# Fewer stores and more loads on the way of k through HBM in global attention

## The chip, the cores and the metric

The kernel runs on one core of a Trainium2 chip. The metric is device time in microseconds (us) of one execution. A profiled execution carries a trace: what every engine did, when each DMA was issued and when it landed, and the clock that TensorE was granted, as a share of 2.4 GHz.

## The reference

The input x has 16 sequences of 512 tokens with 128 features. Six steps each add to x: a mixture of experts, a causal attention, the mixture again, a two-layer local attention block, a rotary attention, and the local block again. The change is in the two global attentions. Each has 16 heads of 8 features and lets a token look at the whole sequence (the causal one at the tokens up to itself). Cut to what matters:

```python
# rotary (L1_attn)
qkv = (x @ w_qkv).reshape(B, L, 3, H, D).transpose(2, 0, 3, 1, 4)
q, k, v = (qkv[0], qkv[1], qkv[2])
q = _apply_rope(q, cos, sin)
k = _apply_rope(k, cos, sin)
attn = jnp.einsum('bhqd,bhkd->bhqk', q, k) * scale
attn = jax.nn.softmax(attn, axis=-1)
out = jnp.einsum('bhqk,bhkd->bhqd', attn, v)
# causal (L0_attn): the same without rope, with a causal mask and a softmax that clips its input
```

## The kernel before, in words

The stages run one after the other ("moe", "causal", "moe", "local", "rotary", "local"). The class `GlobalAttention` emits both global attentions; each goes over the 16 sequences in a software pipeline of 32 slots per sequence (`modulo_pipeline`), so while one sequence is in its softmax, the next one is having its q, k and v made. Each engine has its own program with a fixed order; semaphores (`Signal`) tie the engines together.

The scores are multiplied in bfloat16, with q and k each cut into three bfloat16 parts (`SPLIT = 3`) that add up to the float32 value: ScalarE writes part i into `parts` (`move_part`, L1639), GpSimd subtracts it from what is left (`subtract_part`). A part of one tensor is 128 partitions (feature times head) of 512 tokens, 128 KB. The nine products of a part of q with a part of k are done in one matmul of 72 rows (9 pairs of parts times 8 features): each block of 8 rows of `q_rows` meets the block of `k_rows` in the same partitions. That needs another layout, with one feature per partition and heads and tokens along it, and every part several times. SP builds it through HBM in `spread`:

- it waits for a part and stores it to `held` in HBM (L1349); for q three stores, for k five: the parts 0, 1, 2, and then 0 and 1 once more (`K_STORES`);
- it waits until all stores have landed, and issues three loads of 24 rows of 16 KB each, 384 KB, into the partitions 0 to 23, 24 to 47 and 48 to 71 of `rep` (L1355). For q each load reads the parts 0, 1, 2. For k load a starts at part a of the five that are stored, so that the loads read the parts (0, 1, 2), (1, 2, 0) and (2, 0, 1).

SP does this for q (x = 0) and some slots later for k (x = 1), and nothing else in these stages. The three loads of q are thus issued just before the stores of k, on the same queue.

TensorE waits for both at the first score matmul of a sequence (`a_scores`, a == 0, the matmul of L1838). VectorE takes the row maxima from these scores (L1548). A second set of score matmuls (`b_scores`, L1868) has 75 rows, with the negated maxima as three more rows, which ScalarE sends by a small DMA (L1680); ScalarE takes the exponent (L1702), and TensorE multiplies with v (L1886). TensorE keeps one order: score matmuls of the next sequence stand between the b scores and the products with v of the current one, so that a wait at the first of them stops all of it. ScalarE, before it writes part 0 of a sequence, waits for the loads of the sequence before (`spread_x`, in `move_part`).

Of the kernel before, what the change touches and what calls it, by code (L numbers as in the profile page):

```python
# [15 lines left out]
BF16 = mybir.dt.bfloat16  # L16
# [5 lines left out]
NSEQ, SEQ, DIM = 16, 512, 128  # L22
# [3 lines left out]
HEADS, HD = 16, 8  # L26
# [1163 lines left out]
SPLIT = 3  # L1190
PAIR_ROWS = SPLIT * SPLIT * HD
ROWS = PAIR_ROWS + SPLIT
GROUPS = HEADS // 4
Q_STORES = [0, 1, 2]
K_STORES = [0, 1, 2, 0, 1]
PANE = 32
STEPS = 8
SLOTS = GROUPS * STEPS
# [3 lines left out]
class GlobalAttention:  # L1202
# [10 lines left out]
    def __init__(self, ctx, nc, kind):  # L1213
        sig = lambda n, per, unit=1: Signal(ctx, nc, f"{kind}_{n}", per, unit)
        self.kind, self.causal = kind, kind == "causal"
        self.norm = Norm(ctx, nc, kind + "_norm")
        self.xs_ready = sig("xs_ready", 1)
        self.hT_ps = sig("hT_in_psum", 1)
        self.hT_ready = sig("hT_ready", 1)
        self.made = sig("qkv_in_psum", 3 if self.causal else 5)  # L1220
        self.qk_ready = sig("qk_ready", 2)
        self.v_ready = sig("v_ready", 1)
        self.part = sig("part_ready", 6)
        self.rest = sig("rest_ready", 4)
        self.stored_q = sig("stored_q", len(Q_STORES), 16)
        self.stored_k = sig("stored_k", len(K_STORES), 16)
        self.spread_q = sig("spread_q", SPLIT, 16)
        self.spread_k = sig("spread_k", SPLIT, 16)
        self.a_scores = sig("a_scores", GROUPS * ATOPS)
        self.top = sig("top", GROUPS * ATOPS)  # L1230
        self.top_step = sig("top_step", GROUPS * 5)
        self.mT_ps = sig("mT_in_psum", GROUPS)
        self.mT_ready = sig("mT_ready", GROUPS)
        self.m_spread = sig("m_spread", GROUPS, 16)
        self.b_scores = sig("b_scores", 2 * SLOTS)
        self.probs = sig("probs", 2 * SLOTS)
        self.pv = sig("pv", 4 * GROUPS)
        self.oT_ready = sig("oT_ready", GROUPS)
        self.o_ps = sig("o_in_psum", NB)

        self.out_step = sig("out_step", NB * 11 - 2 if self.causal else NB)
        self.on_ready = sig("on_ready", NB)
        self.onT_ps = sig("onT_in_psum", 1)
        self.onT_ready = sig("onT_ready", 1)
        self.proj = sig("proj_ready", 1)
        self.moved = sig("result_stored", 1)
        self.setup = ctx.enter_context(nc.semaphore(kind + "_setup"))
        if self.causal:
            self.tops_clipped = sig("tops_clipped", GROUPS)
            self.floor_ps = sig("floor_in_psum", HEADS)  # L1250
            self.floor = sig("floor_ready", HEADS)
            self.clipped = sig("clipped", 2 * SLOTS)
            self.o_moved = sig("o_moved", NB)
            self.vsum_ps = sig("vsum_in_psum", 1)
            self.vsum_ready = sig("vsum_ready", 1)
            self.vsum_step = sig("vsum_step", 3)
            self.away_ready = sig("away_ready", 1)
            self.tables_made = ctx.enter_context(nc.semaphore(kind + "_tables_made"))
        else:
            self.turn = sig("turn_step", 4)  # L1260
            self.biased = sig("biased", 1)

    def emit(self, nc, run, X, W):
        assert run == 0
        n, first, causal, kind = self.norm, 0, self.causal, self.kind
        wq, wproj = W[kind + "_wqkv"], W[kind + "_wproj"]
        with ExitStack() as ctx:
# [11 lines left out]
            rest = sb("rest", [P, SEQ])  # L1279
            parts = sb("parts", [P, 2, SPLIT, SEQ], BF16)  # L1280
            rep = {x: sb(x + "_rows", [ROWS + 1, 2, HEADS, SEQ], BF16) for x in "qk"}
            held = {x: nc.dram_tensor(f"{kind}_{x}_held", [len(stores) * HD, HEADS, SEQ], BF16).ap()
                    for x, stores in (("q", Q_STORES), ("k", K_STORES))}
            vs = sb("vs", [P, 2, NB, HEADS, PANE])
            tops = sb("tops", [P, 2, NB, HEADS])
            toprest = sb("toprest", [P, NB, 4])
# [48 lines left out]
            @block.sync  # L1335
            def _(sp):
                for s in (self.stored_q, self.stored_k, self.spread_q, self.spread_k):
                    sp.sem_inc(s.sem, s.credit())
                sp.wait_ge(self.setup, 1)

                def spread(g, par, x):

                    name, stores = (("q", Q_STORES), ("k", K_STORES))[x]
                    stored, spread_x = ((self.stored_q, self.spread_q), (self.stored_k, self.spread_k))[x]

                    for n0, i in enumerate(stores):
                        if n0 < SPLIT:
                            sp.wait_ge(self.part.sem, self.part.at(g, 3 * x + i + 1))
                        sp.dma_start(held[name][n0 * HD:(n0 + 1) * HD, :, :], parts[:, x, i, :])\  # L1349
                            .then_inc(stored.sem, 16)  # L1350
                    sp.wait_ge(stored.sem, stored.at(g, len(stores)))
                    rows = SPLIT * HD
                    for a in range(SPLIT):
                        r = HD * a if x else 0
                        sp.dma_start(rep[name][a * rows:(a + 1) * rows, par, :, :], held[name][r:r + rows, :, :])\  # L1355
                            .then_inc(spread_x.sem, 16)

                def body(g, par, there):
                    for s in range(SLOTS):
                        for x in range(2):  # L1360
                            for d, _ in in_slot(s, PARTS[x] + 2):
                                if d in there:
                                    spread(g + d, later(d, par), x)

                modulo_pipeline(sp, first, body)
# [412 lines left out]
            def _(pe):  # L1778
# [49 lines left out]
                def a_scores(g, par, a):  # L1828

                    gr, b, j = a // ATOPS, a % ATOPS // 4, a % 4  # L1830
                    h = 4 * gr + j
                    if a == 0:
                        pe.wait_ge(self.spread_q.sem, self.spread_q.at(g, SPLIT))
                        pe.wait_ge(self.spread_k.sem, self.spread_k.at(g, SPLIT))
                    bank = a_bank[a % 3]
                    pe.wait_ge(self.top.sem, self.top.at(g, before(a, GROUPS * ATOPS)))
                    keys = P * (b + 1) if causal else SEQ
                    ins = pe.matmul(bank[:, 0:keys], rep["q"][0:PAIR_ROWS, par, h, b * P:(b + 1) * P],  # L1838
                                    rep["k"][0:PAIR_ROWS, par, h, 0:keys], start=True, stop=not causal)
                    if causal:  # L1840
                        ins = pe.matmul(bank[:, keys - P:keys], W["ident16"], diag[:, 0, :], start=False, stop=True)  # L1841
                    ins.then_inc(self.a_scores.sem, 1)
# [395 lines left out]
```

## Time and profile before

| What | us |
|---|---|
| three runs, median | 9135.37 |
| three runs, lowest and highest | 9135.05 and 9164.59 |
| the profiled execution | 9140.56 |
| its span, first to last instruction | 9138.8 |
| TensorE busy in it | 8080.1 |

The engines in the profile: PE is TensorE (PEld its weight loads), DVE is VectorE, ACT ScalarE, POOL GpSimd, SP the engine that issues most DMAs; a q behind the name (SPq) means the engine's instruction queue, where DMAs are issued and waits are kept. A row of a timeline gives the start, the duration, the engine, the line, the operation and, in brackets, the idle time before it with what ended it. "x3" is a count of rows merged into one. In a row of stretches the DMA share is the mean busy share of 16 DMA engines and GB/s what they moved; both count a packet, with its whole duration, in the stretch in which it starts, so that in a very short stretch the two of them give the number and the duration of the packets that started there.

### The profile page before, as it was taken

To read this page: it belongs to the slowest core of one execution; us is meant where nothing else is said; L and a number is where in the kernel's file an instruction comes from. 1 tells how busy PE (TensorE), PEld (TensorE's weight loads), DVE (VectorE), ACT (ScalarE), POOL (GpSimd) and SP (SyncE) were. 2 spreads that over 40 slices of the span, in tenths; PEclk is the share of its full clock that TensorE was granted. 3 is DMA by queue.
4 is the path that set the end of the run, shared out by engine and by line. 5 is a ranking of instruction groups with operands and counts; after the bars stand their busy time and mean duration, and the time that the engine had idled before them with its cause. 6 is when DMAs were issued, how large, how long until landed. Compare 5 with 4: busy or idle time off the path is not lost. (4 is left out here: it accounts for less than half of the span.)

```text
span 9138.8 us, 158437 instructions
## 1 busy us (share of the span) xinstructions
PE 8080.1 (88%) x43712; PEld 4614.8 (50%) x43712; DVE 5600.6 (61%) x13785; ACT 4153.8 (45%) x9832; POOL 3155.7 (35%) x3564
## 2 busy tenths in 40 slices
PE   8999677777699989999899986888888999899997
PEld 4555344444355546665566653222224666556664
DVE  3444577777444447776577755666665777567764
ACT  1121255555311116665366641555555566356662
POOL 0000244444300006665266632111113666256660
PEclk9999787777899999999999987888898999999998
DMA  1000121121000000000000001211120000000001
GB/s 32 0 0 0 33 47 41 38 47 47 13 0 0 0 20 1 1 1 4 16 1 0 0 10 32 46 47 47 47 47 21 1 1 1 16 4 1 1 1 37
DMA packets 130692, 160.47 MB, mean 18 GB/s; under 512 B 75743, under 2 KB 120490, under 8 KB 124714
## 3 DMA queue, kind: packets, MB, share of 16 engines
q1 hardware_dynamic: 128042, 151.15, 6.7%
q8 instruction: 216, 3.54, 0.2%
q14 instruction: 514, 4.21, 0.2%
q10 hardware_dynamic: 1920, 1.57, 0.1%
HBM read 96.60 MB, written 37.75 MB: 15 GB/s over the span
## 5 line engine op out<-in xcount | busy, mean ns | idle before, releaser
L996 ACT ACTIVATE loc_probs_s<-loc_s,loc_biases,loc_rn 128x192 f32<-128x192 f32 x2048 | 1029.3, 511 | 588.8 <-DVE loc_biases L893 543.0
L792 POOL TENSOR_TENSOR loc_probs_s<-loc_probs_s,loc_rs 128x384 f32<-128x384 f32 x1024 | 858.4, 838 | 740.9 <-DVE loc_rs L898 740.4
L1548 DVE TENSOR_REDUCE rotary_tops<-rotary_a 128x1 f32<-128x512 f32 x1024 | 654.4, 684 | 386.1 <-PE rotary_a L1838 384.0
L1108 PE MATMUL loc_s<-loc_kT,loc_qT 64*128 64x192 f32 (+1 forms) x4096 | 887.9, 337 | 0.0
L1108 PEld LDWEIGHTS loc_s<-loc_kT,loc_qT 64*128 64x128 f32 x4096 | 611.5, 187 | 384.1 <-issue 384.1
L773 POOL TENSOR_TENSOR loc_rn<-loc_ss,common_minus_half 128x16 f32<-128x16 f32 x256 | 748.3, 2923 | 165.0 <-DVE loc_ss L853 101.9
L905 DVE COPY loc_pT<-loc_p 128x384 f32<-128x384 f32 (+1 forms) x512 | 267.8, 523 | 779.7 <-PE loc_p L1121 635.1
L1702 ACT ACTIVATE rotary_pT<-rotary_b 128x512 f32<-128x512 f32 x1024 | 545.4, 605 | 337.7 <-PE rotary_b L1868 328.2
L259 DVE TENSOR_TENSOR moe_h<-moe_sg,moe_u 128x512 f32<-128x512 f32 x448 | 305.1, 686 | 630.5 <-ACT moe_sg L319 630.5
L319 ACT ACTIVATE moe_sg<-moe_g 128x512 f32<-128x512 f32 x448 | 264.9, 597 | 923.4 <-PE moe_u L365 923.1
L1548 DVE TENSOR_REDUCE causal_tops<-causal_a 128x1 f32<-128x128 f32 (+3 forms) x1024 | 466.7, 485 | 342.8 <-PE causal_a L1841 339.7
L886 DVE TENSOR_REDUCE loc_tops<-loc_s 128x2 f32<-128x384 f32 x1024 | 563.9, 551 | 147.3 <-PE loc_s L1108 98.2
L1119 PE MATMUL loc_p<-common_ident,loc_probs_s 128*128 128x128 f32 x2048 | 619.9, 323 | 10.2 <-ACT loc_pT L957 4.0
L123 POOL TENSOR_TENSOR moe_norm_rstd<-moe_norm_veps,common_minus_half 128x4 f32<-128x4 f32 x32 | 32.2, 1007 | 1723.1 <-DVE moe_norm_veps L106 1723.1
L1838 PE MATMUL rotary_a<-rotary_k_rows,rotary_q_rows 72*128 72x512 bf16 x1024 | 436.3, 427 | 156.6 <-DMA rotary_k_rows<-rotary_k_held 96.2
L381 PE MATMUL moe_d<-stage_wdt,moe_h 64*128 64x128 f32 x2304 | 559.1, 323 | 0.0
L379 PE MATMUL moe_d<-stage_wdm,moe_h 128*128 128x128 f32 x2304 | 549.2, 320 | 0.0
L363 PE MATMUL moe_g<-moe_hTs,stage_wup 128*128 128x512 f32 (+1 forms) x896 | 505.3, 647 | 25.7 <-DVE moe_h L259 25.7
L1068 PE MATMUL loc_qk<-stage_wqkv,loc_hTs 128*128 128x512 f32 x1024 | 495.8, 607 | 16.6 <-DVE loc_t L872 11.2
L271 DVE SCALAR_TENSOR_TENSOR moe_acc<-moe_d,moe_comb,moe_acc 128x128 f32<-128x128 f32 x896 | 252.2, 344 | 407.0 <-PE moe_d L381 398.6
L1698 ACT ACTIVATE causal_pT<-causal_pT 128x512 f32<-128x512 f32 (+3 forms) x1024 | 417.2, 461 | 169.1 <-DVE causal_pT L1564 141.0
L1868 PE MATMUL rotary_b<-rotary_q_rows,rotary_k_rows 75*128 75x512 bf16 x1024 | 427.8, 420 | 69.4 <-ACT rotary_pT L1702 58.6
(262 smaller groups left out, 17715.0 us busy)
## 6 DMA issues: line engine op xcount, KB each, us to landing
causal_q_rows<-causal_q_held SPq DMA_DIRECT2D x48, 384.0 KB
causal_k_rows<-causal_k_held SPq DMA_DIRECT2D x48, 384.0 KB
rotary_q_rows<-rotary_q_held SPq DMA_DIRECT2D x48, 384.0 KB
rotary_k_rows<-rotary_k_held SPq DMA_DIRECT2D x48, 384.0 KB
causal_k_held<-causal_parts SPq DMA_DIRECT2D x80, 128.0 KB, 3.2
rotary_k_held<-rotary_parts SPq DMA_DIRECT2D x80, 128.0 KB, 5.2
ffn_shifted<-stage_Y SPq DMA_DIRECT2D x64, 128.0 KB
ffn_shifted<-stage_Y SPq DMA_DIRECT2D x64, 127.0 KB
```

The source lines that it names most:

```text
L363: pe.matmul(gate_bank[u % 2][0:m, :], W["wup"][:, col:col + m], hT[:, par, :], start=True, stop=True)
L379: pe.matmul(o, h[:, q % 2, j, b * P:(b + 1) * P], W["wdm"][:, e, :], start=True, stop=False)
L381: ins = pe.matmul(o, h[r:r + TAIL, q % 2, tail, b * P:(b + 1) * P], W["wdt"][r:r + TAIL, q, :], start=False, stop=True)
L773: pl.tensor_tensor(rn[:, t, :], ss[:, :], W["minus_half"][:, 0:2 * LH], ALU.pow)\
L792: pl.tensor_tensor(p_, p_, rs[:, k, :].unsqueeze(2).broadcast_to([P, 2, BAND]), ALU.mult)\
L886: v.tensor_reduce(top[:, k, :], s3, AX.X, ALU.max, negate=True).then_inc(self.top.sem, 1)
L996: act.activation(probs[:, k % 8, j, H:2 * P], s_bank[k % 2][:, j * BAND:(j + 1) * BAND], ACT.Exp, bias=bias[:, k, j:j + 1], scale=rn[:, k ...
L1068: ins = pe.matmul(qk_bank[:, part], hT[:, par, t * P:(t + 1) * P], wqkv[:, part], start=True, stop=True)
L1108: ins = pe.matmul(bank[:, j * BAND + skip:(j + 1) * BAND], qT[rows, t % 2, h // 2, :], kT[rows, h // 2, t * P - WINDOW + skip:(t + 1) * P] ...
L1119: ins = pe.transpose(o[:, 0:P], probs[:, k % 8, j, P:2 * P], W["ident"])
L1548: v.tensor_reduce(tops[:, par, b, h:h + 1], a_bank[a % 3][:, 0:keys], AX.X, ALU.max, negate=True).then_inc(self.top.sem, 1)
L1702: act.activation(p_, b_bank[(2 * s + i) % 3][:, :], ACT.Exp).then_inc(self.probs.sem, 1)
```

## The change

k goes to HBM once per part, three stores as for q. The loads are written as a list of (first block of 8 rows in SBUF, first part in HBM, number of parts). For k that gives five: the parts (0, 1, 2) to block 0, (1, 2) to block 3, (0) to block 5, (2) to block 6 and (0, 1) to block 7; 24, 16, 8, 8 and 16 rows. What lands in `k_rows` is the same. For q the list gives the three loads as they were. The semaphores count accordingly: three for the stores of k, five for its loads, and TensorE waits for all five.

```diff
-Q_STORES = [0, 1, 2]
-K_STORES = [0, 1, 2, 0, 1]
+Q_LOADS = [(0, 0, 3), (3, 0, 3), (6, 0, 3)]
+K_LOADS = [(0, 0, 3), (3, 1, 2), (5, 0, 1), (6, 2, 1), (7, 0, 2)]
...
-        self.stored_k = sig("stored_k", len(K_STORES), 16)
+        self.stored_k = sig("stored_k", SPLIT, 16)
...
-        self.spread_k = sig("spread_k", SPLIT, 16)
+        self.spread_k = sig("spread_k", len(K_LOADS), 16)
...
-                    for n0, i in enumerate(stores):
-                        if n0 < SPLIT:
-                            sp.wait_ge(self.part.sem, self.part.at(g, 3 * x + i + 1))
-                        sp.dma_start(held[name][n0 * HD:(n0 + 1) * HD, :, :], parts[:, x, i, :])\
+                    for i in range(SPLIT):
+                        sp.wait_ge(self.part.sem, self.part.at(g, 3 * x + i + 1))
+                        sp.dma_start(held[name][i * HD:(i + 1) * HD, :, :], parts[:, x, i, :])\
                             .then_inc(stored.sem, 16)
-                    sp.wait_ge(stored.sem, stored.at(g, len(stores)))
-                    rows = SPLIT * HD
-                    for a in range(SPLIT):
-                        r = HD * a if x else 0
-                        sp.dma_start(rep[name][a * rows:(a + 1) * rows, par, :, :], held[name][r:r + rows, :, :])\
-                            .then_inc(spread_x.sem, 16)
+                    sp.wait_ge(stored.sem, stored.at(g, SPLIT))
+                    for to, i, count in loads:
+                        sp.dma_start(rep[name][to * HD:(to + count) * HD, par, :, :],
+                                     held[name][i * HD:(i + count) * HD, :, :]).then_inc(spread_x.sem, 16)
...
-                        pe.wait_ge(self.spread_k.sem, self.spread_k.at(g, SPLIT))
+                        pe.wait_ge(self.spread_k.sem, self.spread_k.at(g, len(K_LOADS)))
```

## Rows read from the trace of the kernel before

**Rows 1.** The page, its first lines: span, and busy time by engine

```profile
span 9138.8 us, 158437 instructions
PE 8080.1 (88%) x43712; PEld 4614.8 (50%) x43712; DVE 5600.6 (61%) x13785; ACT 4153.8 (45%) x9832; POOL 3155.7 (35%) x3564
```

**Rows 2.** Who waited for L1355; then PE's waits (us, times, longest)

```profile
  PE rotary_a L1838: 120.7, 16
  PE causal_a L1838: 88.4, 16
...
PE rotary_a L1838 <- DMA rotary_k_rows<-rotary_k_held: 96.2, 15, 9.3
PE causal_a L1838 <- DMA causal_k_rows<-causal_k_held: 65.7, 15, 5.8
```

**Rows 3.** Timeline of a rotary sequence: start us, us, engine, line, operation, [idle]

```profile
6023.14 1.13 SPq L1355 DMA_DIRECT2D rotary_q_rows<-rotary_q_held  x3
6024.38 5.26 SPq L1349 DMA_DIRECT2D rotary_k_held<-rotary_parts  x5
...
6027.70 0.62 ACT L1639 ACTIVATE rotary_parts<-rotary_rest 128x512 bf16<-128x512 f32 x1
...
6033.83 1.45 SPq L1355 DMA_DIRECT2D rotary_k_rows<-rotary_k_held  x3
...
6043.41 0.60 PE L1838 MATMUL rotary_a<-rotary_k_rows,rotary_q_rows 72*128 72x512 bf16 x1 [4.86 <-DMA rotary_k_rows<-rotary_k_held]
...
6093.95 6.18 SPq L1349 DMA_DIRECT2D rotary_q_held<-rotary_parts  x3
```

**Rows 4.** Stretches: busy us (PE, PEld, DVE, ACT, POOL), clock, DMA share, GB/s

```profile
6039.40:6042.80 3.40, 0.00 (x0) 0.00 (x0) 0.00 (x0) 0.00 (x0) 1.26 (x1) 0.83 0.48 101
6043.00:6048.00 5.00, 4.59 (x15) 1.08 (x16) 1.65 (x3) 1.19 (x2) 0.00 (x0) 0.50 0.02 3
```

**Rows 5.** The same view, around one store of a part of q

```profile
6018.20:6018.80 0.60, 0.60 (x5) 0.20 (x2) 0.52 (x1) 0.22 (x1) 0.49 (x1) 1.00 0.64 219
```

**Rows 6.** SP's issues by line: duration ns min/median/max, first, last start

```profile
L1355 SPq DMA_DIRECT2D rotary_k_rows<-rotary_k_held x48: 315/359/695, 5662.2 to 6820.0; - x48
...
L1349 SPq DMA_DIRECT2D causal_q_held<-causal_parts x48: 319/342/348, 1034.0 to 2258.5; - x48
```

**Rows 7.** SP's own waits over the run: us, times, longest

```profile
SPq L1355 <- DMA rotary_k_held<-rotary_parts: 75.7, 16, 7.4
SPq L1355 <- DMA causal_k_held<-causal_parts: 37.8, 16, 6.8
SPq L1355 <- DMA causal_q_held<-causal_parts: 26.7, 16, 2.4
SPq L1355 <- DMA rotary_q_held<-rotary_parts: 20.5, 16, 1.4
```

**Rows 8.** DMA issues: count, KB each, median us to landing

```profile
causal_k_held<-causal_parts SPq DMA_DIRECT2D x80, 128.0 KB, 3.2
rotary_k_held<-rotary_parts SPq DMA_DIRECT2D x80, 128.0 KB, 5.2
...
causal_q_held<-causal_parts SPq DMA_DIRECT2D x48, 128.0 KB, 1.7
```

**Rows 9.** Stretches: loads of k rows, and a 128-partition load (5595)

```profile
6035.20:6035.30 0.10, 0.10 (x2) 0.00 (x0) 0.10 (x2) 0.00 (x0) 0.00 (x0) 1.00 0.77 328
6036.00:6041.00 5.00, 1.94 (x13) 1.18 (x10) 2.38 (x4) 2.56 (x5) 2.36 (x6) 1.00 0.80 170
6041.00:6041.50 0.50, 0.00 (x0) 0.00 (x0) 0.00 (x0) 0.00 (x0) 0.00 (x0) 1.00 0.15 33
...
5595.00:5596.00 1.00, 0.00 (x0) 0.00 (x0) 0.00 (x0) 0.00 (x0) 0.00 (x0) 0.50 0.94 380
...
1187.50:1192.00 4.50, 2.15 (x14) 0.95 (x12) 4.45 (x9) 3.25 (x8) 3.78 (x10) 0.92 0.76 157
```

More of the change, by code:

```diff
@@ L1224, in __init__ @@
         self.rest = sig("rest_ready", 4)
-        self.stored_q = sig("stored_q", len(Q_STORES), 16)
-        self.stored_k = sig("stored_k", len(K_STORES), 16)
+        self.stored_q = sig("stored_q", SPLIT, 16)
+        self.stored_k = sig("stored_k", SPLIT, 16)
         self.spread_q = sig("spread_q", SPLIT, 16)
-        self.spread_k = sig("spread_k", SPLIT, 16)
+        self.spread_k = sig("spread_k", len(K_LOADS), 16)
         self.a_scores = sig("a_scores", GROUPS * ATOPS)
@@ L1281, in emit @@
             rep = {x: sb(x + "_rows", [ROWS + 1, 2, HEADS, SEQ], BF16) for x in "qk"}
-            held = {x: nc.dram_tensor(f"{kind}_{x}_held", [len(stores) * HD, HEADS, SEQ], BF16).ap()
-                    for x, stores in (("q", Q_STORES), ("k", K_STORES))}
+            held = {x: nc.dram_tensor(f"{kind}_{x}_held", [SPLIT * HD, HEADS, SEQ], BF16).ap() for x in "qk"}
             vs = sb("vs", [P, 2, NB, HEADS, PANE])
@@ L1341, in spread @@
                 def spread(g, par, x):
-                    name, stores = (("q", Q_STORES), ("k", K_STORES))[x]
+                    name, loads = (("q", Q_LOADS), ("k", K_LOADS))[x]
                     stored, spread_x = ((self.stored_q, self.spread_q), (self.stored_k, self.spread_k))[x]
-                    for n0, i in enumerate(stores):
-                        if n0 < SPLIT:
-                            sp.wait_ge(self.part.sem, self.part.at(g, 3 * x + i + 1))
-                        sp.dma_start(held[name][n0 * HD:(n0 + 1) * HD, :, :], parts[:, x, i, :])\
+                    for i in range(SPLIT):
+                        sp.wait_ge(self.part.sem, self.part.at(g, 3 * x + i + 1))
+                        sp.dma_start(held[name][i * HD:(i + 1) * HD, :, :], parts[:, x, i, :])\
                             .then_inc(stored.sem, 16)
-                    sp.wait_ge(stored.sem, stored.at(g, len(stores)))
-                    rows = SPLIT * HD
-                    for a in range(SPLIT):
-                        r = HD * a if x else 0
-                        sp.dma_start(rep[name][a * rows:(a + 1) * rows, par, :, :], held[name][r:r + rows, :, :])\
-                            .then_inc(spread_x.sem, 16)
+                    sp.wait_ge(stored.sem, stored.at(g, SPLIT))
+                    for to, i, count in loads:
+                        sp.dma_start(rep[name][to * HD:(to + count) * HD, par, :, :],
+                                     held[name][i * HD:(i + count) * HD, :, :]).then_inc(spread_x.sem, 16)
                 def body(g, par, there):
```

## Prediction

> **What bounds the kernel now.** I read the page first: TensorE is busy 88% of the span of 9138.8 us, so whatever stops TensorE shows in the time [rows 1]. Then I asked who waits for the line that loads the rows (L1355). In the two global attention stages the first score matmul of every sequence waits for the k rows: 120.7 us over the 16 sequences of the rotary stage and 88.4 us in the causal stage; without the first sequence of a stage, which has no work beside it, 96.2 us over 15 (6.4 us each) and 65.7 us over 15 (4.4 us each) [rows 2]. The timeline of one rotary sequence shows the chain: the third part of k is written by ScalarE at 6027.70, the five stores of k are issued from 6024.38 on, their landing lets SP issue the three loads at 6033.83, and TensorE starts at 6043.41 after 4.86 us of idle [rows 3]. From 6039.4 to 6042.8 TensorE, VectorE and ScalarE all show 0.00 us and GpSimd 1.26 us, which is the last work of another sequence; so nothing covers this wait, and what moves the landing of k moves the rest of the stage one for one [rows 4]. In the 5 us after the stall the granted clock is 0.50, which is 1.2 GHz [rows 4]; the stall is long enough for that already, so I price no change of it.
>
> So two pieces of the chain are touched, once per sequence, 32 times in all: from ScalarE's last part to the landing of the stores, and from there to the landing of the loads.
>
> **The stores: two fewer (a gain).** Both dropped stores are issued after the third part, so they lie on the chain. One store alone: in the window around it 219 GB/s for 0.6 us is 131 KB, and a busy share of 0.64 of 16 engines for 0.6 us is 0.38 us on each engine [rows 5]. Two of them cost at least 0.77 us, where all five queue up behind the loads of q, which are issued just before (6023.14) and use the same queue [rows 3]. The other end: the two issues at 0.34 us each [rows 6], and SP's wait for the landing falls from that of k to that of q. In the causal stage that is (37.8 - 26.7)/16 = 0.7 us, together 1.4 us; in the rotary stage (75.7 - 20.5)/16 = 3.5 us [rows 7], but most of this is the q load that runs ahead in the queue, and the change leaves it there. The landing medians, 5.2 and 3.2 us for k against 1.7 us for q, say the same [rows 8]. I take 0.77 us in the rotary and 1.1 us in the causal stage, nearest to the row of the store itself: 16 x 0.77 + 16 x 1.1 = 30 us gained.
>
> **The loads: five instead of three, the same bytes (a loss).** Bytes: three loads of 384 KB, now loads of 384, 256, 128, 128 and 256 KB. At the rates of the two stages, 170 and 157 GB/s with a busy share of 0.80 and 0.76 of the engines, 1,179,648 bytes take 6.9 and 7.5 us; I use 7.2 us, 2.4 us a load [rows 9]. A row is 16 KB in one partition and travels as one packet: a window with two such starts (328 GB/s x 0.1 us = 33 KB) has 0.77 x 16 x 0.1 / 2 = 0.62 us for each, 26.6 GB/s; in the steady stretch an engine moves 170/(0.80 x 16) = 13.3 GB/s, 1.23 us a row [rows 9]. About 12 engines are busy, so 72 rows are six rounds of 1.2 us.
>
> Why half speed? Not the engines and not HBM: a load into 128 partitions runs at 380/(0.94 x 16) = 25 GB/s for each engine. Nor a cap on the total alone: the one row that starts in the last half microsecond (33 GB/s x 0.5 us) takes 0.15 x 16 x 0.5 = 1.2 us although the others run out beside it and nothing starts behind [rows 9]. What is left is the block of neighbouring rows in SBUF (or their source) that is moved at one time: 24 rows give some 160 GB/s, while 128 rows give over twice that. A load of 8 rows is 8 packets, so it can occupy at most 8 engines, and all of them then work in 8 neighbouring rows, where now only every second row of 24 is moved at a time.
>
> The trace has no load of 8 or 16 rows, so bounds. Upper end: the rate belongs to the block, 160/24 = 6.7 GB/s a row. Then 8 rows get 53 GB/s, 16 rows 107, and every load takes 2.4 us whatever its size; one behind the other five take 12.0 us, +4.8 us. Lower end: an engine that has a row in each of the five loads carries 2 + 1 + 1 + 1 + 1 = six rows, as now, and at 1.2 us each that is 7.2 us, +0. Below that only if the packets were spread better, which is a rival. Between: the first load stays at 2 x 1.2 us; the four single rows cost 2.4 us where four neighbours move in step and 1.2 us where two do. The engines start a load together and the rows of now keep 1.2 us to the end instead of drifting to the 0.62 us that a lone one has, so I stay a little above the middle: 1.9 us. 2.4 + 4 x 1.9 = 10.0 us, +2.8 us. 32 x 2.8 = 90 us lost.
>
> **What costs nothing.** Two issues more on SP for the loads: x48 with a median of 0.36 us [rows 6], so the fifth is issued about 0.7 us later than the third is now; each engine has two rows of the first load before it (2.4 us), which hides it; without that cover 0.7 us a sequence, 23 us. SP has nothing queued behind them: after the k loads its next issue is at 6093.95 [rows 3]. ScalarE waits for the k loads of the sequence before when it writes the first part, some 60 us after they landed. TensorE's wait now counts five landings instead of three and is otherwise the same; behind it stand all score matmuls and, through them, VectorE and ScalarE, as now. The q path keeps its three stores and three loads.
>
> **The sum.** 90 - 30 = +60 us. Against the profiled execution, 9140.6 us, that is 9201; it lies 0.06% above the median of the runs, 9135.4, to which I refer the forecast: 9195 us.
>
> **The rivals.**
> Forecast, the block limits and the engines are partly in step: single rows of 1.55 to 2.2 us, so 1.4 to 4.0 us more a load phase, net 45 - 30 = +15 to 128 - 30 = +98: 9150 to 9233. For it: the half rate of a row in a load of 24 rows beside the full rate into 128 partitions [rows 9].
> Rival 0, the block limits and the engines stay in step: every load takes 2.4 us, +4.8 us a sequence, 154 - 30 = +124 us, 9259. For it: the rows of now keep their 1.2 us to the end; against it: the loads of 16 rows put engines to work that the loads of 8 leave alone, so that some run ahead, and a lone row takes 0.62 us [rows 9]. By the Trainium skill, "SBUF — State Buffer", section "Door 1: The DMA port swizzle", four neighbouring partitions share one of 16 ports of about 27 GB/s; 24 rows reach six ports, 163 GB/s, with which the trace's 157 and 170 agree; 8 rows reach two ports, 54 GB/s, which no row here shows, and that speaks against this change.
> Rival 1, on the other side, the load phase keeps its length: if half speed is a fixed price of a 16 KB row in one partition, or a cap of about 165 GB/s on the queue, then six rows are six rows and only the stores count: -30 us, 9105. For it: bytes, the longest engine's six rows and the queue are the same. Against it: the two rows that took 0.62 us, and the last one that still took 1.2 us [rows 9]. It decides where the five loads take under 0.94 us more than the three (30/32): below that the change is no loss.
> Rival 2, better spread: 72 rows on 16 engines instead of 12 are 4.5 rounds instead of six; 1.2 us a sequence less, 38 + 30 = 68 us gained, 9067. Against it: two loads of 8 rows hold at most 8 engines each, and nothing shows that they would be other engines than those of the first load. By the Trainium skill, "DMA: Bandwidth & Descriptors", section "Why a DMA increments its semaphore by 16 and not by 1", a load takes the largest divisor of its rows up to 16 and the lowest-numbered engines; the trace's 0.76 and 0.80 of 16 for 24 rows agree with 12, and no row numbers the engines.
> Rival 3, the change does not save what it says: if the landing of the stores is set by the q loads alone, the two dropped stores give nothing and the loss is bare: 9225.
>
> **How the numbers follow.** Forecast 0.55, rival 0 0.15, rival 1 0.20, rival 2 0.05, rival 3 0.05. A difference below 0.5% (45.7 us, lines at 9090 and 9181) is about what a measurement of this kernel cannot tell from no change. Of the forecast's 0.55 somewhat over a third lies below 9181: 0.20 same, 0.35 slower. Rivals 0 and 3 are slower, rival 1 is same but for 0.01, rival 2 faster. So faster 0.06, same 0.39, slower 0.55. The range takes in the forecast's 9150 to 9233, rival 3, half of rival 0 and most of rival 1: 9098 to 9260. The forecast's own range stands above because cases of both signs hold much of the chance.
>
> **What would show it.** In the profile after: the landing median of the k stores falls below 5.2 and 3.2 us and SP's wait for them by about 0.4 to 0.8 us; the stretch from SP's first k load to the first score matmul grows from 9.6 us by about 2.8 us; in it the rate falls from 160 to 170 GB/s towards 118 (1,179,648 bytes in 10 us), and single rows take 1.9 us and more. TensorE's wait for the k rows grows from 209 to about 270 us. If that stretch stays at 9.6 us, rival 1 is right; if it shrinks to 8.5, rival 2. I would be wrong, too, if the longer stall changed how long the clock stays at 0.50.

## The result, and the profile after

The changed kernel takes 9230.47 us (median; 9228.89 to 9241.12) against 9135.21 us for the kernel before, run beside it: a ratio of 1.0099, 95% interval 1.0077 to 1.0121, some 95 us slower. The forecast was 9195 us, also slower, so the sign and the mechanism can be followed, while a third of the loss was not foreseen.

The profiled execution of after has a span of 9239.3 us, 100.5 us more than before [rows 1]. First its span and busy time by engine, from the page:

```profile
span 9239.3 us, 158409 instructions
PE 8094.8 (88%) x43712; PEld 4616.2 (50%) x43712; DVE 5604.4 (61%) x13785; ACT 4158.5 (45%) x9832; POOL 3155.8 (34%) x3564
```

No engine has more instructions, and TensorE is busy 15 us longer. The loss is waiting, for the most part. Who waited for the loads (L1351 now), and PE's own waits (us, times, longest):

```profile
  PE rotary_a L1834: 173.3, 16
  PE causal_a L1834: 138.0, 16
...
PE rotary_a L1834 <- DMA rotary_k_rows<-rotary_k_held: 145.1, 15, 13.1
PE causal_a L1834 <- DMA causal_k_rows<-causal_k_held: 110.8, 15, 9.0
```

Together 311.3 us instead of 209.1 [rows 2]: 102 us more, about the whole loss. The same rotary sequence as in [rows 3] on the timeline of after:

```profile
6097.74 1.13 SPq L1351 DMA_DIRECT2D rotary_q_rows<-rotary_q_held  x3
...
6098.98 4.29 SPq L1347 DMA_DIRECT2D rotary_k_held<-rotary_parts  x3
...
6102.30 0.62 ACT L1635 ACTIVATE rotary_parts<-rotary_rest 128x512 bf16<-128x512 f32 x1
...
6108.13 1.76 SPq L1351 DMA_DIRECT2D rotary_k_rows<-rotary_k_held  x5
...
6123.11 0.60 PE L1834 MATMUL rotary_a<-rotary_k_rows,rotary_q_rows 72*128 72x512 bf16 x1 [9.96 <-DMA rotary_k_rows<-rotary_k_held]
```

From q's first load to k's first load there are 10.39 us instead of 10.69, and from k's first load to the first score matmul 14.98 us instead of 9.58; TensorE idles 9.96 us instead of 4.86. Inside the loads (stretches, the columns of [rows 4]):

```profile
6112.20:6119.50 7.30, 0.94 (x9) 0.75 (x7) 0.78 (x2) 1.00 (x3) 2.37 (x6) 0.78 0.76 92
...
6118.00:6120.00 2.00, 0.00 (x0) 0.00 (x0) 0.00 (x0) 0.00 (x0) 0.00 (x0) 0.50 0.52 66
...
6121.50:6126.50 5.00, 3.39 (x12) 0.70 (x12) 1.38 (x2) 1.19 (x2) 0.00 (x0) 0.50 0.01 3
```

The DMA engines are about as busy as before (0.76 of 16 for 0.80), but move 92 GB/s instead of 170 [rows 9]: 92/(0.76 x 16) = 7.6 GB/s an engine instead of 13.3. All compute engines stand still at the end of it, and the clock is at 0.50 before the wait ends and behind it, as it was behind the shorter wait of before [rows 4].

For all 16 sequences I take three lengths from the records of the DMA packets, as means: the **load phase** (start of the first 16 KB row of k to the end of the last), the **chain** (SP's first load issue of q to the end of the last row of k), and the length of a **stage** (its first to its last matmul; for each kernel below, causal first, rotary second). The columns are those of [rows 4]; the granted clock is the third number from the end. Before, then after:

```profile
1029.00:2419.00 1390.00, 1039.64 (x7488) 575.31 (x7487) 946.45 (x2370) 768.88 (x1681) 572.29 (x1183) 0.78 0.17 41
5632.00:6918.00 1286.00, 1038.32 (x5120) 347.30 (x5120) 779.63 (x1475) 685.72 (x1297) 219.38 (x446) 0.85 0.19 44
```

```profile
1028.00:2460.00 1432.00, 1047.46 (x7488) 578.12 (x7488) 948.23 (x2372) 768.39 (x1681) 572.29 (x1183) 0.76 0.20 37
5675.00:7022.00 1347.00, 1046.47 (x5120) 347.44 (x5120) 780.96 (x1475) 687.30 (x1297) 219.33 (x446) 0.83 0.21 39
```

Causal is 42 us longer and rotary 61 us: 103 us, where the spans differ by 100.5; the other stages together give or take a few us. A stage length here is that of one execution: in e5 below the rotary stage is 27 us shorter than before while the ratio is 1.0010, so a rotary difference of that size says little by itself. All kernels of this study in one table (us, causal / rotary; the ratio is to the kernel before, run beside each):

| Kernel | load phase of k | chain | stage | ratio, 95% interval |
|---|---|---|---|---|
| before | 8.6 / 8.5 | 20.9 / 20.7 | 1390 / 1286 | 1 |
| after | 12.3 / 12.1 | 23.8 / 23.6 | 1432 / 1347 | 1.0099, 1.0077 to 1.0121 |
| e4, five loads alone | 11.8 / 12.4 | 23.7 / 24.5 | 1435 / 1352 | 1.0131, 1.0110 to 1.0152 |
| e9, three stores alone | 8.4 / 8.1 | 19.8 / 19.4 | 1394 / 1278 | 0.9999, 0.9985 to 1.0013 |
| e5, five loads of 24 rows | 8.2 / 8.1 | 20.1 / 19.8 | 1397 / 1259 | 1.0010, 0.9995 to 1.0026 |
| e1, before with rows apart | 6.6 / 6.6 | 19.0 / 18.5 | 1389 / 1258 | 0.9985, 0.9970 to 0.9999 |
| e2, after with rows apart | 8.1 / 7.9 | 19.7 / 19.0 | 1390 / 1251 | 0.9977, 0.9963 to 0.9992 |
| e3, copies, three engines | 15.5 / 15.5 | 27.7 / 27.9 | 1482 / 1382 | 1.0186, 1.0159 to 1.0212 |
| e6, the same, rows apart | 15.6 / 15.5 | 27.4 / 26.9 | 1478 / 1376 | 1.0179, 1.0161 to 1.0197 |
| e7, copies, eight engines | 8.7 / 8.6 | 22.1 / 22.3 | 1395 / 1304 | 1.0048, 1.0036 to 1.0061 |
| e8, the same, rows apart | 6.8 / 7.0 | 18.9 / 18.9 | 1390 / 1245 | 0.9972, 0.9961 to 0.9984 |
| e10, before, division later | 8.3 / 8.2 | 20.6 / 20.1 | 1372 / 1279 | 0.9975, 0.9960 to 0.9990 |
| e11, e2 with division later | 8.1 / 8.0 | 19.8 / 19.1 | 1362 / 1251 | 0.9945, 0.9924 to 0.9966 |

The mean chain is 2.9 us longer in after: the loads give +3.6, the stores -0.7, and 32 x 2.9 = 93 us is about the loss that was measured.

### The profile page after: what moved, and what is told of

The parts are those of the page before. It is cut to its first block and busy times, and to the rows that moved or that the text cites. A ratio compares the mean times of both kernels' runs of the same rounds, so it can differ in the third digit from the quotient of the medians.

```text
span 9239.3 us, 158409 instructions
## 1 busy us (share of the span) xinstructions
PE 8094.8 (88%) x43712; PEld 4616.2 (50%) x43712; DVE 5604.4 (61%) x13785; ACT 4158.5 (45%) x9832; POOL 3155.8 (34%) x3564
## 5 line engine op out<-in xcount | busy, mean ns | idle before, releaser
L1068 PE MATMUL loc_qk<-stage_wqkv,loc_hTs 128*128 128x512 f32 x1024 | 496.9, 609 | 15.9 <-DVE loc_t L872 10.5
```

The costliest lines, as they stand in the source:

```text
L1068: ins = pe.matmul(qk_bank[:, part], hT[:, par, t * P:(t + 1) * P], wqkv[:, part], start=True, stop=True)
```

## The experiments

The theory: neighbouring partitions limit a load, so that 8 rows in 8 neighbouring partitions move hardly faster as 8 packets than one packet alone does elsewhere, and the chain from q's loads to k's last row sets the stage. The rivals: the number of loads, the queue or a cap on the total sets the load phase; the stores give more or nothing; HBM is the limit.

**Taking the change apart: the loads alone (e4), the stores alone (e9).** e4 keeps the five stores and has after's five loads:

```diff
-Q_STORES = [0, 1, 2]
-K_STORES = [0, 1, 2, 0, 1]
+Q_LOADS = [(0, 0, 3), (3, 0, 3), (6, 0, 3)]
+K_LOADS = [(0, 0, 3), (3, 1, 2), (5, 0, 1), (6, 2, 1), (7, 0, 2)]
...
+                    if x:
+                        for i in range(2):
+                            sp.dma_start(held[name][(SPLIT + i) * HD:(SPLIT + i + 1) * HD, :, :], parts[:, x, i, :])\
+                                .then_inc(stored.sem, 16)
```

> Half of the change: all five stores of k as before, but the five loads of the change (they read the first three parts; the two extra stores are made and not read). Theory: the load phase grows by 3.6 us a sequence as in the changed kernel, without the gain of the stores: 32 x 3.6 = 115 us, 9250 us. If the stores gain nothing: 9230 us, as the changed kernel.

Measured: 1.0131, 120 us slower; the load phase is that of after. PE's waits:

```profile
PE rotary_a L1838 <- DMA rotary_k_rows<-rotary_k_held: 157.0, 15, 13.5
PE causal_a L1838 <- DMA causal_k_rows<-causal_k_held: 119.5, 15, 10.8
```

So the loads alone make the loss, and against e4 the two dropped stores take off 0.0032, some 29 us, though with an uncertainty as large. e9, from after, has three stores and three loads:

```diff
-K_LOADS = [(0, 0, 3), (3, 1, 2), (5, 0, 1), (6, 2, 1), (7, 0, 2)]
+K_LOADS = [(0, 0, 3), (3, 0, 3), (6, 0, 3)]
```

> The store side alone: three stores of k as after, and three loads of 24 rows in the old partitions, which read the parts 0, 1, 2 each time, as q's loads do. Left out: k's rows are not turned by one part from load to load, so the scores hold only three of the nine pairs of parts, three times each; the work of every engine and every DMA is otherwise that of the kernel before without its two stores. Theory: SP's first k load is issued 0.5 to 0.7 us earlier (after against before shows 0.7, and against the five loads behind five stores 0.5), load phase 8.5 us as before or 7.8 as q's: in rotary 16 x 0.7 = 11 us, in causal 0 to 11 us, since gains there have gone into the wait for GpSimd: ratio 0.9975 to 0.999. Rival, two stores are worth what was forecast, 30 us: 0.9967. Rival, nothing: 1.000.

Measured: 0.9999. SP's first load of k came 0.85 us earlier, and the chain was 1.1 to 1.2 us shorter; the rotary stage became 8 us shorter, causal none, and in the time nothing can be told: the interval still holds the theory's 0.9985 to 0.999, and excludes the forecast's 30 us. PE's waits show where it went; first e9's, then the one line of the same kind of before:

```profile
PE rotary_a L1834 <- DMA rotary_k_rows<-rotary_k_held: 80.4, 15, 8.5
PE causal_m L1843 <- POOL causal_topp L1410: 75.3, 30, 6.0
...
PE causal_a L1834 <- DMA causal_k_rows<-causal_k_held: 47.9, 15, 4.6
```

```profile
PE causal_m L1847 <- POOL causal_topp L1414: 55.2, 26, 6.3
```

In causal TensorE's wait for the k rows fell from 65.7 [rows 2] to 47.9 us, and its wait for GpSimd's `causal_topp` (the row maxima, split into parts for the rows of q) rose from 55.2 to 75.3: the sum, 120.9 and 123.2 us, stood still.

**The number of loads (e5).** The kernel before, with the second and third load of k cut in two by heads: five loads, each in 24 neighbouring partitions.

```diff
+                        half = HEADS // 2 if x and a else HEADS
+                        for h in range(0, HEADS, half):
+                            sp.dma_start(rep[name][a * rows:(a + 1) * rows, par, h:h + half, :],
+                                         held[name][r:r + rows, h:h + half, :]).then_inc(spread_x.sem, 16)
```

> Before, with five loads of k made another way: the first load whole, the second and the third each cut into two by heads, so that all five have 24 rows and 8 or 16 KB a row. Theory (block of neighbouring partitions): 24 rows a load on 12 engines as before, no loss: 9135 us, 15 us either way. Rival (the number of loads costs, by issue, completion or semaphore): like the loads of the change, 9235 to 9250 us.

Measured: 1.0010, and a load phase of 8.1 to 8.2 us, no longer than before's. Two more loads of 24 rows, two more issues on SP and a wait for five landings cost nothing that shows. What is left for the loss of after is the 8 and 16 rows, which the next runs test.

**Rows apart (e1, e2).** Instead of neighbouring partitions, load a of q and k writes the partitions a, a + 3, a + 6 and so on. The pairs of parts that meet stay the same. In the kernel before:

```diff
-                        sp.dma_start(rep[name][a * rows:(a + 1) * rows, par, :, :], held[name][r:r + rows, :, :])\
+                        sp.dma_start(rep[name][a:PAIR_ROWS:SPLIT, par, :, :], held[name][r:r + rows, :, :])\
```

> The five stores and three loads of before; only the partitions change: load a writes its 24 rows to every third partition (a, a+3, ... of the 72) instead of 24 neighbours, for q and k alike. Same sources in HBM, same bytes, same engines, same issues, the same 72 products. Theory (neighbouring partitions share a rate, so the load is held back by how many rows of one block are written at once): a row falls from 1.2 to about 0.65 us, the k load phase from 8.5 us (first packet to last) to 4 to 5 us; q's loads end sooner too, so k's stores land earlier in the rotary stage; TensorE's wait for k, 6.4 us a sequence in the rotary and 4.4 us in the causal stage, mostly goes: about 150 to 180 us less, 8955 to 8985 us. Rival (a fixed price of a 16 KB row, or a cap of the queue or of HBM): nothing moves, 9135 us.

and in the kernel after, with the blocks of 8 rows of the five loads laid out in the same way:

```diff
-                        sp.dma_start(rep[name][to * HD:(to + count) * HD, par, :, :],
+                        at = SPLIT * HD * (to % SPLIT) + to // SPLIT
+                        sp.dma_start(rep[name][at:at + SPLIT * (HD * count - 1) + 1:SPLIT, par, :, :],
```

> The changed kernel, three stores and five loads of 3, 2, 1, 1 and 2 parts, with the rows of a load on every third partition. Theory (block of neighbouring partitions): the five loads lose their price, the k load phase falls from 12.2 us to 4 to 5 us, and the two stores fewer count besides: 8940 to 8980 us, not slower than the spread version of before. Rival (five loads cost by their number, or by the six rows that the first eight engines carry while others idle): still some 95 us above the spread or unspread before, 9230 us, or 95 us above the first run of this call.

The five loads lost most of their price. With after's stores and loads and nothing but other partitions, e2 is at 0.9977 where after is at 1.0099, and its load phase fell from 12.2 to 8.0 us. e1 shortened before's phase from 8.5 to 6.6 us, so five loads still take 1.4 us longer than three where the rows are apart, instead of 3.6. The packets show about 8 rows under way from 6 to 7 us after the first start in e2, where e1 keeps 12 until its loads run out: this rest fits the rival's uneven share of the engines. A stretch in e1's loads, to be held against 0.80 and 170 [rows 9]:

```profile
6029.50:6034.00 4.50, 2.01 (x13) 1.20 (x11) 2.45 (x4) 2.56 (x5) 2.00 (x6) 1.00 0.79 208
```

The same busy share, the same bytes, and 16.5 GB/s an engine instead of 13.3. The edit changes the place in SBUF alone, so that place is shown to limit the loads of before and of after. By the Trainium skill, "SBUF — State Buffer", section "Door 1: The DMA port swizzle", four neighbouring partitions share a port, and the partition 32 further on shares it too. Both runs missed what was expected of them (some 150 to 180 us less; e1 is at 0.9985, e2 at 0.9977). The 4 to 5 us expected of the load phase took only neighbours to share a rate. If the twelve rows under way are six partitions apart (0, 6, ... 66), which no record of a packet tells, the pairs 6 and 36, 18 and 48, 30 and 60 would share one, which agrees with a mean row of 0.97 us instead of 0.61; no run separates that from a cap near 208 GB/s in such loads.

The other part of the miss is the price of the time that was saved. e1's two stages, and PE's waits in e1:

```profile
1031.00:2420.00 1389.00, 1043.55 (x7488) 581.42 (x7486) 946.34 (x2369) 768.55 (x1681) 573.10 (x1183) 0.78 0.15 41
5633.00:6891.00 1258.00, 1051.56 (x5120) 350.10 (x5120) 780.78 (x1474) 688.53 (x1297) 219.70 (x446) 0.85 0.16 45
```

```profile
PE causal_m L1847 <- POOL causal_topp L1414: 89.8, 30, 5.4
PE rotary_a L1838 <- DMA rotary_k_rows<-rotary_k_held: 60.9, 15, 6.9
PE causal_a L1838 <- DMA causal_k_rows<-causal_k_held: 34.4, 15, 3.7
```

In rotary the wait for the k rows fell by 35.3 us, from 96.2 [rows 2] to 60.9, for a chain that is 16 x 2.2 = 35 us shorter; the stage became 28 us shorter. In causal the wait for the k rows fell by 31.3 us and that for GpSimd rose by 34.6: nothing gained.

**Three stores, and each load with three copies of one part (e3, e6, e7, e8).** A layout that needs neither five stores nor short loads: load a of k brings part a three times, and q keeps its parts 0, 1, 2. In e3 the copies are the outer dimension of the source:

```diff
+                        src = held[name][a * HD:(a + 1) * HD, :, :].unsqueeze(0).broadcast_to([SPLIT, HD, HEADS, SEQ])\
+                            if x else held[name][:, :, :]
+                        sp.dma_start(rep[name][a * rows:(a + 1) * rows, par, :, :], src).then_inc(spread_x.sem, 16)
```

> Three stores of k as after, and three loads of 24 neighbouring rows as before: load a now brings part a three times (blocks a, a, a), and q keeps the parts 0, 1, 2 in each load, so the nine pairs of parts are the same and nothing is left out. It is the store side of the change alone. Theory (the landing of k starts about 0.7 us earlier, the loads keep their length of 8.5 us): 32 x 0.7 = 22 us less than the kernel before, ratio 0.9975; if the causal stage gives its part back to its next wait, half of that, 0.9988. Rival, the stores give nothing: ratio 1.000. Rival, the source matters (the three copies of a row come from one place in HBM): the load phase leaves 8.5 us, each us of it 32 us or 0.35%.

e6 is e3 with the rows apart (`rep[name][a:PAIR_ROWS:SPLIT, par, :, :]`):

> The same three stores and three loads, and load a writes the partitions a, a + 3, a + 6 and so on, for q and k. Theory (block of neighbouring rows limits; rotary takes gains one for one, causal hands them to its wait for GpSimd): load phase of k 6.6 us, as where only the spreading was done; rotary 28 + 16 x 0.7 = 39 us shorter, causal unchanged: ratio 0.9955 to 0.997, faster than both kernels and than five spread loads. Rival, the spread packets do not gain from fewer stores, or the same source row read by three loads' packets at a time slows them: ratio 0.998 or above, load phase 8 us or more.

Both were over 160 us slower, against the theory of both. The rivals allowed for it (a load phase that leaves 8.5 us at 32 us each, one of 8 us or more), with a reason, the one source in HBM, that e7 tests. A stretch in the middle of e3's k loads:

```profile
6169.00:6181.00 12.00, 1.27 (x9) 1.08 (x9) 1.28 (x2) 1.50 (x4) 2.37 (x6) 0.68 0.19 82
```

0.19 x 16 = 3.0 engines at 82/3.0 = 27 GB/s, every row in 0.61 us: each engine moved as much as for a lone row [rows 9], and three of them carried 72 rows one after the other. The outer dimension of the source is 3. In e7 it is the feature, 8 entries, and the three copies lie inside:

```diff
-                        src = held[name][a * HD:(a + 1) * HD, :, :].unsqueeze(0).broadcast_to([SPLIT, HD, HEADS, SEQ])\
-                            if x else held[name][:, :, :]
+                        src = held[name][a * HD:(a + 1) * HD, :, :].unsqueeze(1).broadcast_to([HD, SPLIT, HEADS, SEQ])\
+                            if x else held[name].rearrange("(c f) h s -> f c h s", f=HD)
```

> As the run with stores alone, but the source of a load is listed feature by feature (8 entries of three copies) instead of copy by copy (3 entries of eight features), and q likewise; the rows land in 24 neighbouring partitions. In the two runs before, 72 rows of 0.61 us took 15.5 us, which is 2.8 rows at a time: three engines carried everything. Theory (a load is dealt out over as many engines as its source has leading entries): now eight engines, nine rows each, at least 9 x 0.61 = 5.5 us; in neighbouring partitions the block limits them to the 157 to 170 GB/s of 24 neighbouring rows, 7.2 to 8.5 us. Then the stores show alone: rotary 16 x 0.7 = 11 us and up to 16 x 1.0 us more for the loads, causal between nothing and the same: ratio 0.995 to 0.9985. Rival, reading one row of HBM three times is what was slow: the load phase stays near 15 us, ratio 1.018.

and e8 is e7 with the rows apart:

> The same with load a in the partitions a, a + 3, a + 6 and so on, so that the eight engines start in partitions nine apart. Theory (the partitions are served in groups of four, p and p + 32 by the same server: the eight rows then never share one): every row takes 0.61 us, the k loads 9 x 0.62 = 5.6 us at 211 GB/s, against 8.5 before; the first packet comes 0.6 us later, as in the spread loads. With the stores that is 2.3 + 0.7 = 3.0 us a sequence: rotary about 48 us shorter, causal between nothing and the same, ratio 0.990 to 0.996. Rival, a cap on the total (the 12 engines of the spread loads reached 1.18 MB in 6.6 us, 179 GB/s): rows of 0.73 us and 6.6 us, 2.0 us a sequence, ratio 0.996 to 0.998. Rival, the source: near 15 us, ratio 1.018.

The load phase of e7 fell from 15.5 to 8.6 us, so reading one row of HBM three times is not slow; the dealing over engines was. It is still slower than before, 1.0048, because both of its loads suffer: q's rows, too, come over eight engines and their first row 0.5 us later, so k's stores stand behind them longer. The chain is 1.2 to 1.6 us longer, 32 x 1.4 = 45 us, and 0.0048 is 44. In e8 eight rows are at work, in partitions nine apart; a stretch in its k loads and its two stages, then PE's waits:

```profile
5795.50:5799.50 4.00, 2.06 (x14) 1.26 (x11) 2.51 (x5) 2.56 (x5) 1.42 (x6) 1.00 0.48 205
...
1028.00:2418.00 1390.00, 1046.60 (x7488) 580.53 (x7488) 946.41 (x2371) 768.83 (x1681) 572.39 (x1183) 0.77 0.11 38
5628.00:6873.00 1245.00, 1037.69 (x5120) 346.54 (x5119) 779.79 (x1474) 686.19 (x1297) 219.41 (x446) 0.86 0.12 42
```

```profile
PE causal_m L1845 <- POOL causal_topp L1412: 94.4, 30, 6.3
PE rotary_a L1836 <- DMA rotary_k_rows<-rotary_k_held: 60.7, 15, 5.8
PE causal_a L1836 <- DMA causal_k_rows<-causal_k_held: 22.1, 9, 4.0
```

0.48 x 16 = 7.7 engines at 26.7 GB/s each; the median row took 0.61 us, against 0.73 by the rival with a cap at 179 GB/s. With other partitions alone, the mean row went from 0.91 (e7) to 0.68 us. The phase was 5.9 to 6.4 us in 15 of the 32 sequences and up to 8.6 in the others; why stays open. Rotary became 41 us shorter, 48 were expected; causal stayed at 1390, with 94.4 + 22.1 = 116.5 us in its two waits. The ratio, 0.9972, misses its range of 0.990 to 0.996: it stands for 26 us, while the two profiled executions differ by 42, so the 41 us of rotary are in part the chance of one execution. e8 and e2 beat both kernels, by some 25 and 21 us against before, and can't be told from each other.

**The floor of the causal stage (e10, e11).** Why does GpSimd split the maxima too late? The timeline of e1 around one such wait (start, duration, engine, line; L1445 to L1470 are the division of the finished sequence's output, block by block, L1414 the split maxima):

```profile
1187.07 0.41 POOL L1470 TENSOR_TENSOR causal_on<-causal_ot,causal_den 128x128 f32<-128x128 f32 x1
...
1187.44 0.17 DVE L1554 TENSOR_SCALAR causal_tops<-causal_tops 128x16 f32<-128x16 f32 x1
...
1189.45 2.91 POOL L1458 TENSOR_TENSOR causal_den<-causal_den,stage_numbers 128x16 f32<-128x16 f32 x1
...
1194.37 0.41 POOL L1470 TENSOR_TENSOR causal_on<-causal_ot,causal_den 128x128 f32<-128x128 f32 x1
1194.73 0.22 POOL L1414 TENSOR_TENSOR causal_topp<-causal_tops,stage_numbers 128x16 bf16<-128x16 f32 x1
...
1196.30 0.48 PE L1847 MATMUL causal_m<-ident,causal_topp 128*12 128x128 bf16 x3 [3.81 <-POOL causal_topp L1414]
```

The maxima had been there since VectorE's clip at 1187.44, but the second division, some 7 us, stands ahead of them in GpSimd's order. e10 is the kernel before, and e11 is e2, with the second block's division behind the splitting (GpSimd alone):

```diff
-                            for d, _ in in_slot(s, O[b]):
+                            for d, _ in in_slot(s, (44, 50, 51, 52)[b]):
                                 if d in there and causal:
                                     output(g + d, b)
```

> The kernel before with one step of GpSimd moved in the causal stage: the division of the second block of 128 tokens of the finished sequence (some 6 us of GpSimd) stands behind the splitting of the next sequence's third group of row maxima instead of ahead of it. Everything else is as before. It tests the reason for the causal stage's floor: in the run with rows apart TensorE idled 3.8 us at a turn of the maxima (1196.30) while GpSimd ran two such divisions, from 1182 to 1194.4, and only then split the maxima. Theory (the order on GpSimd is the bound behind k): TensorE's wait for the split maxima falls well below its 55 us, but with k as late as before part of that goes back to the wait for k: ratio 0.996 to 1.000. Rival, another bound lies right behind: the wait falls and the stage stays at 1390, 1.000. Rival on the other side: TensorE or ScalarE wait for the division that is now late, ratio over 1.002.

> The five loads of after with rows apart (0.9977 by itself, causal stage 1390 us, TensorE's wait for the split maxima 79 us and for k 41 us in causal) and the same step of GpSimd moved. Theory: the causal stage can now follow the shorter chain, 16 x 1.2 us = 19 us, and up to 40 us if the wait for the maxima goes altogether: stage of 1350 to 1371 us, ratio 0.993 to 0.9955. Rival, another bound lies right behind: the stage stays within 5 us of 1390, ratio 0.997 to 0.998. Rival on the other side: waits for the late division, over 0.999.

Both came in as the theory had it, 0.9975 and 0.9945. e10's ratio alone would fit the rival that the stage stays at 1390 as well; its causal stage of 1372 us and TensorE's wait for the maxima, 37.0 us instead of 55.2 with the wait for k unchanged at 65.4, speak for the theory:

```profile
PE causal_a L1838 <- DMA causal_k_rows<-causal_k_held: 65.4, 15, 6.4
PE causal_m L1847 <- POOL causal_topp L1414: 37.0, 15, 3.7
```

The causal stage and PE's waits in e11:

```profile
1030.00:2392.00 1362.00, 1060.39 (x7487) 587.37 (x7486) 948.10 (x2369) 769.04 (x1681) 574.55 (x1183) 0.77 0.15 39
```

```profile
PE causal_a L1835 <- DMA causal_k_rows<-causal_k_held: 42.5, 15, 3.8
...
PE causal_m L1844 <- POOL causal_topp L1411: 36.8, 15, 4.0
```

TensorE's wait for the maxima is 36.8 us instead of e2's 79, that for k stays at 42.5 instead of 40.8; the stage is 28 us shorter than e2's. With the order changed, a shorter chain pays in causal too: from e10 to e11 it is 0.8 us shorter (16 x 0.8 = 13 us), the stage 10 us. e11 has the lowest ratio here, some 50 us faster than before; its interval just meets those of e2, e8 and e10.

## Why the prediction was right, and where it was off

**What bounds the kernel: right upward in the main, wrong downward.** "What moves the landing of k moves the rest of the stage one for one" holds for a loss in the sum: after 32 x 2.9 = 93 us for 95, e4 32 x 3.3 = 107 for 120, e7 45 for 44. How close these come is partly luck, for by stages it is looser. In after causal grew by 42 us for a chain of 16 x 2.95 = 47, rotary by 61 for 16 x 2.9 = 46; in e7's profiled execution causal grew by 5 for 20 and rotary by 18 for 25. In causal a part of the loss is taken up by the wait for `causal_topp`, which fell from 55.2 us to 43.4 in after and 35.2 in e7 (after's line, then e7's):

```profile
PE causal_m L1843 <- POOL causal_topp L1410: 43.4, 16, 6.0
```

```profile
PE causal_m L1845 <- POOL causal_topp L1412: 35.2, 18, 6.3
```

For a gain the rule doesn't hold. Every kernel with a shorter chain and the old order on GpSimd has a causal stage of 1389 to 1397 us, whatever it saved; only rotary gets shorter. The rows of [rows 4], in which nothing covers the wait, are from a rotary sequence, and the prediction carried them over to causal. I read the waits for the k rows [rows 2] and did not ask what would be last in causal if they shrank; the wait for `causal_topp`, 55.2 us, stood in the same view. That it is this wait which takes the gain shows in the sums of the two waits (120.9, 123.2, 124.2 and 116.5 us in before, e9, e1 and e8), and e10 and e11 tested it: with GpSimd's order changed the floor of 1389 us gave way, to 1372 and 1362.

**The loads: the mechanism right, the term mis-sized.** +2.8 us a sequence was forecast, +3.6 measured (12.2 - 8.55). Both lengths were too short. That of now, 7.2 us, came from all bytes at the steady rate, without the beginning and the end of the loads, where fewer rows are under way. The timeline had the better number: 43.41 - 33.83 = 9.58 us from the issue to the matmul [rows 3], which the prediction itself gives as 9.6, less the 0.92 us until the first row. And the five loads took 12.2 us, not 10.0. The forecast had the first load's two rows an engine at 1.2 us and the four single rows at 1.9; the rows, a dozen at a time in the order of their starts, took 1.1, 1.85, 2.7, 2.3, 1.9 and 1.8 us. What was missed is that the loads run into each other: the packets show 12 rows under way at first, 16 from 2 to 5 us after the first start, 12 from 6 to 7 us and 8 from 9.5 to 10.5 us, and the second dozen already took 1.85 us, where it took 1.13 in before. The length is nearly that of the upper end, five times 2.4, but not for its reason: with each load in step behind the other the last load, of 16 rows, would have 16 under way, and there are 8. So some engines had run ahead, as the prediction held against rival 0, and the engines were partly in step. Against the true 8.55 us the 12.2 cost 3.6 us; the two lengths were too short by 1.35 and 2.2 us and partly cancel, which is luck, and the time came out at the top of the forecast's own 9150 to 9233 us. Before's packets show that 12 of 24 rows are moved at one time; that these are every second row is an assumption of the prediction, since no record tells the engine or the partition of a packet.

**The stores: the size about right, the worth of it not.** 0.77 and 1.1 us were forecast; after shows 0.7 in both stages, e9 0.85. 30 us were credited, 22 are there in after's chain. Alone the same two stores are worth nothing that can be told (e9, 13 us either way): in causal the gain is given back, and of 16 x 1.2 = 20 us in rotary the profile shows 8. Taken off a chain that has become longer they seem to count (after against e4, 29 us with an uncertainty as large). The rival that the stores give nothing because the q loads alone set their landing falls: SP's first load of k did come earlier.

**What costs nothing.** Right: e5 has two loads and two issues more and stays at 1.0010. ScalarE's first part comes some 50 us after the k loads have landed, not 60 (6043.41 to 6093.95 [rows 3]), which changes nothing. Rival 1, a price for each row or a cap on the queue, falls with e2, whose queue and rows are those of after. Rival 2, better spread, falls with after itself (its 4.5 rounds instead of six would have been 1.8 us a sequence, not 1.2). The clock, priced at nothing: the means granted fell from 0.78 to 0.76 and from 0.85 to 0.83 in the two stages. TensorE's busy time rose by 8 us in each, but e1 and e8 differ by 14 us in rotary without a longer stall, so a share of the clock can't be read from that. The chain explains 93 of 95 us in the sum, but only 46 of 61 in rotary; whether the 15 us between are the clock or the chance of one execution stays open.

**The signs named in advance.** The rate and the row times were to show it and did: 92 GB/s ("towards 118"), rows of 2.1 us on average behind the first twelve. TensorE's wait was to grow to 270 and grew to 311 us. One sign was wrong in kind. SP's own waits and the landings of k's stores (us, times, longest; median us to landing):

```profile
SPq L1351 <- DMA rotary_k_held<-rotary_parts: 83.4, 16, 8.0
SPq L1351 <- DMA causal_k_held<-causal_parts: 46.8, 16, 7.4
```

```profile
causal_k_held<-causal_parts SPq DMA_DIRECT2D x48, 128.0 KB, 6.5
...
rotary_k_held<-rotary_parts SPq DMA_DIRECT2D x48, 128.0 KB, 8.0
```

Both were to fall and rose, from 75.7, 37.8 [rows 7] and 3.2, 5.2 [rows 8], although the landing came earlier. The wait now begins after the third issue instead of the fifth, and the median is one over three stores which all stand behind q's loads, no longer over five of which the late ones waited less. A wait or a latency is measured from its own start; when the change moves the start, only a fixed point (here q's first load) tells.

## What to carry to other kernels

A DMA of few long rows into neighbouring partitions was limited here by the partitions and not by the engines, so the same bytes in more, smaller loads can be slower; lay its rows out apart, and look at the moved rate for each busy engine (27 GB/s free, 13 for 24 neighbours, 7.6 for 8 and 16). Take the length of a transfer from the timeline, not from the steady rate, and before a gain on a wait is counted, look for the wait next to it: a loss is paid for the most part, a gain only down to the next bound.

## What the runs showed of the hardware

The engines that take part in a load follow the outer dimension that the source lists: 3 entries kept 3.0 engines busy (e3), 8 entries 7.7 (e8). The Trainium skill, "DMA: Bandwidth & Descriptors", section "Why a DMA increments its semaphore by 16 and not by 1", gives this as the largest number up to 16 that divides the slowest dimension on both sides, and the two runs agree.

Rows apart cost something at the issue: SP's instruction for such a load took 0.70 us instead of 0.36 [rows 6] and the first row started 1.50 instead of 0.92 us after it. From the lines of L1355 in e1:

```profile
L1355 SPq DMA_DIRECT2D causal_k_rows<-causal_k_held x48: 690/700/1096, 1052.4 to 2267.3; - x48
L1355 SPq DMA_DIRECT2D rotary_k_rows<-rotary_k_held x48: 699/705/726, 5662.4 to 6794.4; - x48
```

This half microsecond for each of q and k takes back part of what e1, e2 and e8 gain in the loads. The rows in copies (e3, e7) had the same delay of 1.45 to 1.6 us with neighbouring partitions too, so distance is not needed for it; e3's q loads, which kept the plain pattern, started after 0.92 us.
